# Moving the late modulation products and the down weights' two halves to GpSimd in a transformer block

### Which function is being tuned?

```python
mod = (silu(c) @ wmod).reshape(1, 6, 1, -1)             # sa, ca, ga, sb, cb, gb
ga, gb = [(2 * (g >= 0) - 1) * maximum(abs(g), 0.25) for g in (ga, gb)]
h = layernorm(x) * (1 + ca) + sa
x = x + ga * (causal_attention(h @ w_qkv + b_qkv) @ w_out + b_out)
h = layernorm(x) * (1 + cb) + sb
gate, up = split(h @ dequant(gate_up).T)                 # 2 x 1408
y = (silu(gate) * up) @ dequant(down).T                  # 512
x = x + gb * y / sqrt(mean(y * y) + 1e-6)
```

### What does the change do?

The late modulations' products go to GpSimd and their sums to ScalarE (a copy with an accumulator). The down scales are split once, in fp16, into a high half (lowest bit cleared) and the rest, stored in DRAM and loaded as pairs; GpSimd multiplies each down piece by both, straight into the high and low part, and the copy by ScalarE and the difference by VectorE are gone. Eleven pieces instead of six are decoded in chunk 4, none but one in the last group. The gates are spread by eight transposes of a broadcast column. The output projection does row tile 0 ahead of tile 1's last parts, 10 instead of 28 filler transposes follow, and the second normalization's order changes. The loads of w_out and b_out are issued earlier, and two maxima units move from chunk 4 to chunk 3.

```diff
@@ -71,8 +71,8 @@
     UNITS_AT = {(2, 3): 4, (2, 4): 2, (2, 5): 2, (2, 6): 4, (2, 7): 4,
-                (3, 0): 4, (3, 1): 4, (3, 2): 4, (3, 3): 2, (3, 4): 2, (3, 5): 2, (3, 6): 2, (3, 7): 4,
-                (4, 0): 4, (4, 1): 4, (4, 2): 4, (4, 3): 4, (4, 4): 4, (4, 5): 4}
+                (3, 0): 4, (3, 1): 4, (3, 2): 4, (3, 3): 2, (3, 4): 2, (3, 5): 2, (3, 6): 4, (3, 7): 4,
+                (4, 0): 4, (4, 1): 4, (4, 2): 4, (4, 3): 4, (4, 4): 4, (4, 5): 2}
...
@@ -96,8 +96,8 @@
-    DECODED_EARLY = (0, 1, 1, 1, 1, 0, 1, 1)
-    DECODED = [(1, 1, 1, 1, 1), (1, 1, 1, 1, 2), (1, 1, 1, 1, 1), (2, 1, 1, 1, 0)]
+    DECODED_EARLY = (1, 1, 1, 1, 2, 2, 2, 1)
...
@@ -106,13 +106,15 @@
-    GATE_OUT_AT = range(2, 2 + KT)
-    HIGH_OUT_AT = range(PLACES, PLACES + KT)
-    LOW_OUT_AT = range(PLACES + 1, PLACES + 1 + KT)
-    GAB_AT = 3 * PLACES - 2
+    GATE_OUT_AT = range(1, 1 + KT)
+    HIGH_OUT_AT = range(3, 3 + KT)
+    LOW_OUT_AT = range(4, 4 + KT)
+    GAB_AT = PLACES - 1
+    DSC = IT * D // P
     GU_UNITS = [(n, s, kp) for n in range(IT) for s in range(2) for kp in range(KT // 2)]
     GU_BANKS = 4
-    WARM_UP, STAY_WARM = 28, 28
+    WARM_UP, STAY_WARM = 28, 10
+    OUT_ORDER = [(0, 0), (1, 0), (2, 0), (0, 1), (3, 0), (1, 1), (2, 1), (3, 1)]
...
@@ -120,7 +122,8 @@
     MOD_LOADS = [(0, slice(0, 2)), (0, slice(2, KT)), (1, slice(0, 2))] + [(1, slice(f, f + 1)) for f in range(2, KT)]
-    LATE_AT = {(2, 0): 0, (2, KT): 1, (3, 3): 2, (3, KT + 1): 3}
+    LATE_SUMS_AT = {(2, 0): 0, (2, KT + 2): 1, (3, 2): 2, (3, KT + 1): 3}
+    LATE_MODS_AT = {(2, 2): 0, (3, 0): 1, (3, KT): 2, (3, KT + 3): 3}
...
@@ -179,11 +182,9 @@
         wo_lo = at("wo_lo", "ht", 0, [P, KT, D], F32R)
-        down_scale = at("down_scale_sb", "h_a", 10240, [P, 2, D], F16)
-        down_val = at("down_val", "h_a", 12288, [P, 2, D])
+        down_scale = at("down_scale_sb", "h_a", 10240, [P, 2, 2, D], F16)
...
@@ -426,33 +429,41 @@
             for e in range(NE):
+                if e == NE - 2:
+
+                    sp.wait_ge(dn_halved, 2)
+                    sp.dma_start(io["down_parts"].rearrange("l (p c) -> p l c", c=DSC), dn_split[:, :, :]).then_inc(dn_stored, 16)
+                    sp.dma_start(gab[:, :], io["b_out"].partition_broadcast(P)).then_inc(b_loaded, 16)
                 if e == NE - 1:
                     sp.wait_ge(mods_ready, 6)
                     for n in range(RING):
                         load_piece(n)
+                    sp.wait_ge(tp_done, NE * KT)
+                    sp.dma_start(wo_stage[:, :, :], io["w_out"].rearrange("k p d -> p k d")).then_inc(wo_loaded, 16)
                 for n in range(KT):
                     stack(e, n)
                     if n:
                         unstack(e, n - 1)
+                        if e == NE - 1 and n > 1:
+                            load_piece(RING + n - 2)
                 unstack(e, KT - 1)
             def load_scale(d):
+                if d == 0:
+                    sp.wait_ge(dn_stored, 16)
                 if d >= 2:
                     sp.wait_ge(decoded, NGU + d - 1)
-                sp.dma_start(down_scale[:, d % 2, :], io["down_scales"][d * D:(d + 1) * D].partition_broadcast(P))\
+                sp.dma_start(down_scale[:, d % 2, :, :], io["down_parts"][:, d * D:(d + 1) * D].partition_broadcast(P))\
                   .then_inc(scale_loaded[d % 2], 16)
-            for n in range(RING, NEARLY + RING):
+            for n in range(RING + 2, NEARLY + RING):
                 load_piece(n)
-            sp.wait_ge(tp_done, NE * KT)
-            sp.dma_start(wo_stage[:, :, :], io["w_out"].rearrange("k p d -> p k d")).then_inc(wo_loaded, 16)
             for n in range(NG):
                 sp.wait_ge(parts_out[n], 16 * NE)
             sp.dma_start(x1[:, :, :], io["xq"].rearrange("(t p) d -> p t d", p=P)).then_inc(x1_loaded, 16)
-            sp.dma_start(gab[:, :], io["b_out"].partition_broadcast(P)).then_inc(b_loaded, 16)
...
@@ -487,11 +498,20 @@
                 pool.wait_ge(scale_loaded[d % 2], 16 * (d // 2 + 1))
-                if d >= 2:
-
-                    pool.wait_ge(down_lo_done, d - 1)
-                nc.gpsimd.tensor_tensor(down_val[:, d % 2, :], values_of(NGU + d, D), down_scale[:, d % 2, :], ALU.mult)\
-                  .then_inc(decoded, 1)
+
+                pool.wait_ge(sc_ready, (d // HG + 1) * PLACES * HG)
+                for part, done in enumerate((down_hi_done, decoded)):
+                    nc.gpsimd.tensor_tensor(w_dn[:, d, part, :], values_of(NGU + d, D), down_scale[:, d % 2, part, :], ALU.mult)\
+                      .then_inc(done, 1)
+
+            def late_products(n):
+
+                pool.wait_ge(late_loaded[n % 2], 16 * (n // 2 + 1))
+                if n == 0:
+                    pool.wait_ge(silu_ready, 2)
+                for f in range(KT):
+                    nc.gpsimd.tensor_tensor(mod_late[n % 2][:, f, :], mod_late[n % 2][:, f, :], c_keep[:, :], ALU.mult)\
+                      .then_inc(late_product, 1)
...
@@ -543,6 +563,10 @@
                         constant_row(h)
+                    late_products(0)
+                if e == 3:
+                    for n in range(1, len(MODS_LATE)):
+                        late_products(n)
...
@@ -664,7 +688,7 @@
                 if t == ST - TC:
-                    act.wait_ge(late_used, len(MODS_LATE))
+                    act.wait_ge(late_summed, len(MODS_LATE) * KT)
...
@@ -675,12 +699,12 @@
-            def spread_gates(g):
-
-                act.wait_ge(mods_ready, 6)
-                act.wait_ge(h_lo_done, (NE - 1) * KT)
+            def late_sums(n):
+
                 for f in range(KT):
-                    nc.scalar.activation(gate_diag[:, g, f, :], ident[:, :], ACT.Copy, scale=gates[:, g, f:f + 1]).then_inc(gate_spread, 1)
+                    act.wait_ge(late_product, n * KT + f + 1)
+                    nc.scalar.activation(mod_late[n % 2][:, f, :], mod_late[n % 2][:, f, :], ACT.Copy,
...
@@ -720,10 +745,12 @@
                         load_x(4)
+                    if (e, n) in LATE_SUMS_AT:
+                        late_sums(LATE_SUMS_AT[e, n])
+                    if (e, n) == (2, 0):
+                        load_late(2)
...
@@ -735,8 +762,8 @@
                     copy_values(e, n)
-                    if (e, n) == (2, 1):
-                        load_late(2)
+                    if (e, KT + n) in LATE_SUMS_AT:
+                        late_sums(LATE_SUMS_AT[e, KT + n])
...
@@ -752,12 +779,6 @@
                                          bias=bias_col[:, 2 * KT + g:2 * KT + g + 1]).then_inc(y_hi_done, 1)
-
-            def high_down(d):
-                act.wait_ge(decoded, NGU + d + 1)
-
-                act.wait_ge(sc_ready, (d // HG + 1) * PLACES * HG)
-                nc.scalar.activation(w_dn[:, d, 0, :], down_val[:, d % 2, :], ACT.Copy).then_inc(down_hi_done, 1)
...
@@ -779,21 +800,15 @@
                     high_y(g - 1)
-                if u:
-                    for n in PIECES_AT[u - 1]:
-                        if n >= NGU:
-                            high_down(n - NGU)
-            for n in PIECES_AT[-1]:
-                high_down(n - NGU)
             nc.scalar.preload_act_table(ACT.Sqrt)
             high_y(NG - 1)
             for t in range(RT):
                 act.wait_ge(mv2_done, t + 1)
                 nc.scalar.activation(rstd2[:, 0, t:t + 1], mv2[:, t, 1:2], ACT.Sqrt, bias=eps[:, 0:1]).then_inc(sd2_done, 1)
-                if t:
-                    act.wait_ge(mean2_done, t)
-                    nc.scalar.activation(xn[:, t - 1, :], x1[:, t - 1, :], ACT.Identity, bias=minus_mean2[:, t - 1:t],
-                                         scale=rstd2[:, 1, t - 1:t]).then_inc(xn2_done, 1)
+                if t == 0:
+                    act.wait_ge(mean2_done, 1)
+                    nc.scalar.activation(xn[:, 0, :], x1[:, 0, :], ACT.Identity, bias=minus_mean2[:, 0:1],
+                                         scale=rstd2[:, 1, 0:1]).then_inc(xn2_done[0], 1)
...
@@ -902,16 +917,17 @@
-            def late_sum(n, f):
-                if f == 0:
-                    dve.wait_ge(late_loaded[n % 2], 16 * (n // 2 + 1))
-                modulation_sum(MODS_LATE[n], f, mod_late[n % 2], c_keep[:, :])
-
             def late_modulation(n):
+                dve.wait_ge(late_summed, (n + 1) * KT)
                 modulation(MODS_LATE[n])
-                dve.wait_ge(mods_ready, n + 3)
-                dve.sem_inc(late_used, 1)
+            def split_scales():
+
+                dve.wait_ge(dn_loaded, 16)
+                nc.vector.tensor_scalar(dn_split[:, 0, :].bitcast(I16), dn_split[:, 1, :].bitcast(I16), 0xFFFE - 2 ** 16, None,
+                                        ALU.bitwise_and).then_inc(dn_halved, 1)
+                dve.wait_ge(dn_halved, 1)
+                nc.vector.tensor_tensor(dn_split[:, 1, :], dn_split[:, 1, :], dn_split[:, 0, :], ALU.subtract).then_inc(dn_halved, 1)
...
@@ -1032,15 +1048,14 @@
```

(130 more changed lines are left out.)

### What does the profiler show before the change?

How to read it: one execution, slowest core, us unless ns; L and a number is a source line. 1 busy time by engine, 2 the same in 40 slices (tenths; PEclk the granted TensorE clock), 3 DMA queues, 4 the chain that set the end, 5 groups by cost and what they waited for, 6 DMA issues and landing times.

```text
span 279.1 us, 6050 instructions; the slowest of 8 cores (270.9 to 279.1 us)
## 1 busy us (share of the span) xinstructions
PE 247.8 (89%) x2332; PEld 181.9 (65%) x2332; DVE 206.6 (74%) x436; ACT 158.9 (57%) x312; POOL 97.8 (35%) x105
## 2 busy tenths in 40 slices
PE   5579999976999989999999897999867997899991
PEld 3476788954666656666655475678646785678870
DVE  3198780486668998979959948989999267787754
ACT  5538668626721276153105794798937617787763
POOL 1023632790660009300000073143473102786760
PEclk9999999999999999999999998899995799999999
DMA  7999578846867764054582895153533000000001
GB/s 161 296 318 285 189 198 208 232 112 178 245 170 246 221 200 143 6 209 126 169 248 88 214 343 136 53 132 118 117 98 55 6 0 2 1 0 2 0 1 75
DMA packets 29294, 39.09 MB, mean 140 GB/s; under 512 B 2897, under 2 KB 18129, under 8 KB 29266
## 3 DMA queue, kind: packets, MB, share of 16 engines
q1 hardware_dynamic: 25136, 31.34, 38.8%
q10 hardware_dynamic: 4130, 7.37, 9.4%
HBM read 33.46 MB, written 5.24 MB: 139 GB/s over the span
## 4 chain that ended last, share of the span: by engine, by line
PE 37%; DVE 22%; DMA 14%; POOL 7%; issue 7%; SPq 6%; ACT 5%; POOLq 0%; ACTq 0%; DVEq 0%
PE bank L1284 15%; PE bank L1400 6%; POOL gsum L574 5%; PE bank L1267 5%; DMA xs<-in_xq 5%; PE banks_mx L1305 4%; DMA packed_sb<-in_packed_gu 4%; DVE banks_mx L961 3%; DMA q_parts<-parts 3%; DVE packed_sb L989 3%; SPq L382 3%; DMA q_st<-q_parts 3%; PE banks_mx L1426 2%; PE banks_tp L1225 2%; DVE banks_tp L961 2%
## 5 line engine op out<-in xcount | busy, mean ns | idle before, releaser
L668 ACT COPY v<-bank 128x512 f32<-128x512 f32 x16 | 9.4, 588 | 31.4 <-PE bank L1284 31.4
L660 ACT ACTIVATE parts<-bank,bias_col 128x512 f16<-128x512 f32 (+1 forms) x20 | 12.9, 643 | 23.4 <-PE bank L1267 17.5
L1173 DVE SCALAR_TENSOR_TENSOR gu<-bank,sc,gu 128x256 f32<-128x256 f32 x44 | 19.6, 480 | 6.8 <-ACT gu L809 6.5
L947 DVE SCALAR_TENSOR_TENSOR parts<-bank,bias_col,parts 128x512 f16<-128x512 f32 (+1 forms) x20 | 13.7, 687 | 14.4 <-ACT parts L660 14.2
L770 ACT ACTIVATE prob<-bank 128x480 f32<-128x480 f32 (+2 forms) x40 | 19.2, 535 | 8.7 <-PE bank L1377 8.7
L966 DVE TENSOR_REDUCE max_part<-banks_mx 128x2 f32<-128x1024 f32 x14 | 17.1, 1222 | 8.9 <-PE banks_mx L1305 8.9
L522 POOL TENSOR_TENSOR ha_lo<-ht,ha_hi 128x512 fp32r<-128x512 f32 x10 | 12.8, 1287 | 30.2 <-ACT ha_hi L651 30.0
L809 ACT ACTIVATE gu<-bank,sc 128x256 f32<-128x256 f32 x44 | 19.0, 472 | 5.8 <-PE bank L1455 5.8
L1453 PE MATMUL bank<-h_hi,w_gu_sb 128*128 128x256 f16 x88 | 20.1, 274 | 2.4 <-DVE h_lo L1164 1.2
L989 DVE TENSOR_SCALAR packed_sb<-packed_sb,shift 128x704 int32<-128x704 int32 (+1 forms) x27 | 20.0, 741 | 2.8 <-DMA packed_sb<-in_packed_gu 2.8
L493 POOL TENSOR_TENSOR down_val<-packed_sb,down_scale_sb 128x512 f32<-128x512 f16 x11 | 13.9, 1263 | 22.0 <-DVE w_dn L1062 10.1
(11 more groups left out here) (179 smaller groups left out, 682.7 us busy)
## 6 DMA issues: line engine op xcount, KB each, us to landing
k_st<-k_parts SPq DMA_DIRECT2D x48, 128.0 KB, 3.3
packed_sb<-in_packed_gu SPq DMA_DIRECT2D x16, 352.0 KB, 5.6
k_parts<-parts SPq DMA_DIRECT2D x16, 256.0 KB, 4.0
mod_late<-in_wmod ACTq DMA_DIRECT2D x4, 1024.0 KB, 8.4
xs<-in_x ACTq DMA_DIRECT2D x3, 1024.0 KB, 11.3
packed_sb<-in_packed_dn SPq DMA_DIRECT2D x11, 256.0 KB, 2.7
w_stage<-in_w_qkv SPq DMA_DIRECT2D x2, 1024.0 KB, 16.4
mod_first<-in_wmod SPq DMA_DIRECT2D x3, 512.0 KB, 11.9
```

The lines of the kernel that those rows point to most:

```text
L1173: nc.vector.scalar_tensor_tensor(out=gu[:, n % 2, s, kp, :], in0=gu_ps[i % GU_BANKS][:, R:2 * R], scalar=sc_gu[:, s * IT + n, 2 * kp + 1:2 ...
```

### How long did it take before?

| Stretch, us | What runs | PE busy | DVE busy | ACT busy | POOL busy | clock |
|---|---|---|---|---|---|---|
| 86 to 103 | chunk 3, maxima | 16.06 | 16.36 | 6.57 | 0 | 1.00 |
| 103 to 119 | chunk 3 | 15.91 | 14.02 | 7.25 | 8.92 | 1.00 |
| 135 to 145 | chunk 4 | 10.00 | 7.12 | 1.72 | 0 | 1.00 |
| 145 to 153 | chunk 4 | 8.00 | 7.40 | 3.12 | 0 | 1.00 |
| 153 to 172 | attention | 15.70 | 15.15 | 15.29 | 7.53 | 1.00 |
| 172 to 190 | attention | 17.31 | 15.75 | 13.10 | 5.03 | 0.91 |
| 217 to 229 | end of it (223.4), projection | 12.00 | 4.57 | 4.31 | 0.88 | 0.86 |
| 229 to 237 | normalization | 6.16 | 6.29 | 4.97 | 1.20 | 1.00 |
| 237 to 270 | gate, up, down | 31.80 | 24.68 | 25.07 | 25.44 | 1.00 |

### What did the forecast say?

With VectorE shedding 16 of its 57 us in 153 to 217 us, TensorE was to set the pace there: 280.3 - 7.5 - 0.5 - 1.5 - 0.5 = 270.3 us, 8 times in 10 between 266 and 276.

### Faster or slower?

Slower: a run takes 3.8% more time than it did.

The changed kernel takes 291.18 us in the median against 280.59 us: a ratio of 1.0378 (95% interval 1.0321 to 1.0436), slower by more than 10 us.

What follows compares the result with a forecast made beforehand.

Steps and rivals of the forecast that it cites:

- the late sums that leave VectorE: Ahead of 153 us: they leave VectorE and transposes save TensorE about 1 us; five further pieces take half back: -0.5 us.
- the one sentence on how it could end slower: ScalarE's in-order sums wait for GpSimd's late products, eleven pieces overrun chunk 4, products slow VectorE: 283 us; slower 0.07.
- half a microsecond net gain ahead of the attention: Ahead of 153 us: small gains, half taken back as five further pieces fill VectorE in chunk 4: -0.5 us.
- 7 to 8 us back: From 153 to 223.4 us: of TensorE's 9.2 us idle and some 6 us lost to reduced clock, 7 to 8 return.
- the chain of GpSimd, ScalarE and VectorE: Attention: down pieces pass product, copy, difference; GpSimd waits 10.1 us for VectorE, ScalarE 6.8 us for GpSimd.
- forecast -1.5: After the attention: row tile 0 ready about 1.4 us earlier, VectorE's projection wait shrinks, normalization overlaps: -1.5 us.
- forecast -0.5: Behind the attention and normalization: -0.5 us for the difference left over there; the gate and up stage, 33 us, stays.
- VectorE's wait for the projection: After the attention: this 1.7 us wait shrinks because row tile 0 is ready about 1.4 us earlier.

### Why was the prediction wrong?

The forecast was a gain of 10 us to 270.3 us; the kernel took 291.18 us against 280.59 us, a ratio of 1.0378.

**The main cause is order, not work.** Two engines that work through their queues in order were made to wait for something that came late, ahead of work that TensorE needed. With nothing changed but those two orders (ScalarE's first sums of the late modulations some units later, and the fifth to eighth packed loads issued right behind each store of key parts), the same change took 275.24 us against 278.77 us, ratio 0.9880. That is 5 points of the ratio, more than the whole loss.

- *Ahead of chunk 4 (the last 512 keys) the prediction expected no loss.* It counted the late sums that leave VectorE, and left ScalarE's wait to the one sentence on how it could end slower. ScalarE waited 8.8 us (core 2) for products that GpSimd made only after 8.0 us of memsets, and all of chunk 2 stood behind: the last turn (transpose) of chunk 4 came 8.8 us later. Moving these sums alone took the kernel to 281.98 us, ratio 1.0102. The mechanism was named, together with others, and given a chance of 0.07 with 283 us. The rows that decide it (where GpSimd stands when ScalarE arrives) are in the trace of before, where on core 2 the eight memsets run from 52.5 to 60.5 us and ScalarE makes its first 512-column parts of chunk 2 at 53.7 us; the prediction doesn't use them.
- The Trainium skill, "TensorE: Matmul & The Clock Gate", section "Architectural detail: the array is 16× 32×32, not 1× 128×128", states that the queues of ScalarE and VectorE are strict FIFO. The trace agrees: ScalarE made no key part between 55.2 and 67.4 us, while TensorE stood 9.1 us for the low parts that VectorE makes behind it.
- *In chunk 4 the prediction weighed busy time: 28 of 34 us and 5.5 more for five further pieces, so half a microsecond net gain ahead of the attention.* The step that failed is that a queue with room in its sum has room in time. A load of packed words stood in the DMA queue behind the third store of key parts, for which VectorE had yet to make the parts: it was issued at 140.2 us, VectorE wanted the words at 142.3 and had them at 146.8 us. VectorE waited 8.4 us for words in all, and the stage from the last turn to the first score (the first product of queries and keys) grew from 45.2 to 53.1 us. With the loads issued sooner alone the ratio fell to 1.0238; with both orders mended the stage took 45.4 us with all eleven pieces in it. The work didn't quite fit even so: with the next stage, up to the first weighted sum, it takes 54.0 us against 50.6 before, and 51.7 with six pieces instead of eleven.
- *At the start of the attention the prediction put nothing for the earlier products of w_out on GpSimd.* Before, these four products started 0.3 to 3.1 us behind the first weighted sum; in the kernel with both orders mended they start 3.9 to 7.3 us ahead of the first score. Beside them VectorE's shifts and masks took up to 1.67 and 1.49 us instead of 0.58 and 0.53, and TensorE waited for the maxima: from first score to first weighted sum it took 7.0 to 8.6 us instead of 5.4, or chunk 4 was longer by as much. The granted clock behind such a wait was 0.50, and in the kernel with the sums later and six pieces in chunk 4 it was 0.83 over the 30 us from the first score, on all cores, against 0.94 to 1.00 before.
- *In the attention it expected 7 to 8 us back.* In the changed kernel 5.2 us came between the first weighted sum and the output projection (62.6 to 57.4), and 1.9 us were lost just ahead of it. With both orders mended, from first score to projection took 65.8 us against 68.0: 2.2 us back. That term of the sum was put at more than three times what came of it, and it is most of the difference between the 3.5 us that the mended kernel gains and the 10 us forecast. The sign was right and the reason half wrong: the prediction blamed the chain of GpSimd, ScalarE and VectorE for the stalls. With six pieces in chunk 4 the stretch from weighted sum to projection took 63.7 us with both halves on GpSimd and 65.4 us with the old chain, so the chain was worth 1.7 us there (and 2.0 us in the gate and up stage). The five pieces that moved ahead of the attention were worth 6.5 us (63.7 to 57.2, both with the late sums moved). What the prediction didn't count is on the other side: with the old chain and six pieces, as before, but all else changed, the stretch took 65.4 us against 62.6.
- *The tail came out as forecast.* Projection to gate and up went from 12.3 to 10.9 us (forecast -1.5), the gate and up stage from 31.4 to 30.8 (forecast -0.5), and they stay near it (10.9 to 11.5, and 30.8) in each kernel with both halves on GpSimd. VectorE's wait for the projection shrank by 1.2 us, from 1.7 to 0.5, as the prediction said; the shorter filler and the new order of the normalization came with it, and no run separates the three.

What stays open: how much of the 3.4 us between last turn and first weighted sum, and of the lower clock behind them, a later start of the w_out products would give back, as no run puts them back alone; and how far the loads alone, without the moved sums, would go in chunk 4 on each core, as there the stage spread from 45.3 to 52.5 us.

### What carries over to other kernels?

When work moves to another engine, look up in the trace of before what that engine is doing at the moment when its product is wanted, and what stands behind the waiter in the waiter's own queue; a share of busy time answers neither. For each load that is added, find when it is issued and what the issuing queue waits for ahead of it; here that was a store that waited for VectorE itself. This matters because a consumer with spare time still stops if its words come late. And when a change has several parts, mend the order before judging the parts: here the same work was 3.8% slower or 1.2% faster.

### What did the runs show of the hardware?

VectorE's shifts and masks take longer beside a product on GpSimd. From the kernel with later sums and six pieces, core 7:

```profile
186.42 0.43 DVE L1017 TENSOR_SCALAR packed_sb<-packed_sb 128x512 int32<-128x512 int32 x1
186.92 2.44 POOL L504 TENSOR_TENSOR w_dn<-packed_sb,down_scale_sb 128x512 fp32r<-128x512 f16 x2 [13.04 <-DVE packed_sb L1017]
...
190.33 2.47 POOL L504 TENSOR_TENSOR w_dn<-packed_sb,down_scale_sb 128x512 fp32r<-128x512 f16 x2 [0.96 <-DVE packed_sb L1017]
190.36 1.41 DVE L1005 TENSOR_SCALAR packed_sb<-packed_sb,shift 128x512 int32<-128x512 int32 x1
191.81 1.28 DVE L1017 TENSOR_SCALAR packed_sb<-packed_sb 128x512 int32<-128x512 int32 x1
```

The mask took 0.43 us with GpSimd idle and 1.28 us with a product under way; the shift 1.41 us, against 0.48 us where GpSimd was idle. The Trainium skill, "SBUF — State Buffer", section "SBUF: two separate sides", has the pair of ports that the two engines share as an exclusive lock for a whole instruction. The trace fits it: GpSimd's two products end at 192.80 us and the mask, begun at 191.81 us, ends 0.3 us behind them.

Over the attention the cost was small: on core 2 the eleven masks took 7.3 us before and 8.9 us after, the eleven shifts of down pieces 9.6 and 10.6 us. The second half that GpSimd now makes was thus paid in part by VectorE, 2.6 us in masks and shifts, against the 6.7 us of differences (10 of 11 on this core) that it lost. The four products of w_out, once they ran beside the last decodes ahead of the first score, cost more, because TensorE waited for the maxima behind those decodes: 1.7 us at a time in the kernel with six pieces in chunk 4, against 0.4 us before.
